# Powers on GpSimd, a new order of the opening, and feed-forward steps in halves: one transformer layer on eight cores

### What does this kernel compute?

```python
q_amp, k_amp = softplus(x @ Wq_amp.T), softplus(x @ Wk_amp.T)
q_phi, k_phi = pi * tanh(x @ Wq_phi.T), pi * tanh(x @ Wk_phi.T)
q_amp /= sqrt(mean(q_amp**2, over the head's 8) + 1e-6)      # k_amp too
scores = (q_amp*cos(q_phi) . k_amp*cos(k_phi) + q_amp*sin(q_phi) . k_amp*sin(k_phi)) / sqrt(8)
attn = softmax(causal(scores * exp(score_log_scale)))
x1 = layernorm(x + (attn @ (x @ Wv.T)) @ Wo.T)
h = butterfly(x1 @ W_exp + b_exp, up_weights)                # nine stages of pairs, 512 wide
h = butterfly(gelu(h + up_bias), down_weights)
out = layernorm(x1 + h @ W_con + b_con + down_bias)
```

### What does the change do?

The -0.5 power of the mean squares of units 0 and 1 and the two exponentials of the scales go from ScalarE to GpSimd. The opening is put in another order on every engine. GpSimd builds the matrices of the up direction first, then those of the down direction. The steps `up_turn`, `down_mid` and `down_lo` are cut in two halves each, all steps get other slots, and VectorE takes them in another order. Fewer warming products stand in the tail, and the first bias product of the second rows stands ahead of their turn.

```diff
-SPREAD_AT = ((("spread", 2), 0), (("spread", 3), 1), (("spread", 4), 7))
...
-STEPS = ((("up_lo", 0), 19), (("up_lo", 1), 20), (("up_mid", 0), 21), (("up_mid", 1), 22), (("up_turn",), 28), (("o_turn", 0), 32),
-         (("down_mid",), 34), (("attn_turn", 0), 35), (("wo", 0), 36), (("down_lo",), 37), (("x1_turn", 0), 40))
+STEPS = ((("spread", 2), 0), (("spread", 3), 1), (("spread", 4), 5), (("up_lo", 0), 7), (("up_lo", 1), 8), (("up_mid", 0), 12), (("up_mid", 1), 13),
+         (("up_turn", 0), 24), (("up_turn", 1), 25), (("down_mid", 0), 27), (("down_mid", 1), 28), (("down_lo", 0), 30), (("down_lo", 1), 31), (("o_turn", 0), 34),
+         (("attn_turn", 0), 35), (("wo", 0), 36), (("x1_turn", 0), 39))
...
-                pe.wait_ge(rms_done, 1 if u < 2 else 2)
+                if u < 2:
+                    pe.wait_ge(rms_powered, u + 1)
+                else:
+                    pe.wait_ge(rms_done, 1)
...
...
-                        pe.wait_ge(mid_ready, 1)
+                        pe.wait_ge(mid_ready, 2)
...
-                        taken(("down_mid",))
+                        pe.wait_ge(lo_ready, 2)
+                        taken(("down_mid", s[1]))
...
-                    for b in range(HB):
-                        ins = by_strips(m[:, b * D:(b + 1) * D], wide[:, 1, b, :], down_feat[:, b, :])
+                    for i in (0, 1):
+                        b = 2 * s[1] + i
+                        ins = by_strips(m[:, i * D:(i + 1) * D], wide[:, 1, b, :], down_feat[:, b, :])
...
-                    for b in range(HB):
-                        ins = by_strips(m[:, b * P:(b + 1) * P], up_feat[:, b, 0:D], ident[:, :])
+                    for i in (0, 1):
+                        ins = by_strips(m[:, i * P:(i + 1) * P], up_feat[:, 2 * s[1] + i, 0:D], ident[:, :])
...
-                    pe.wait_ge(msq_log, 1)
+                    pe.wait_ge(tanh_done, 4)
...
-                keep_warm(ps_o[:, 0, :], 10)
+                keep_warm(ps_o[:, 0, :], 5)
+                pe.matmul(y_bank(1)[:, 0:D], bias_ones[:, :], out_bias_sb[:, :], start=True, stop=False)
                 step(("x1_turn", 1))
-                keep_warm(ps_o[:, 0, :], 5)
+                keep_warm(ps_o[:, 0, :], 4)
...
             phases(0)
+            pe.wait_ge(heads_ready, 1)
+            mean_squares(0)
             amplitudes(2)
             amplitudes(3)
             amplitudes(4)
-            pe.wait_ge(heads_ready, 1)
-            pe.wait_ge(amp_sum, 1)
-            mean_squares(0)
             mean_squares(1)
             phases(1)
             pe.wait_ge(strips_ready, 1)
             pe.wait_ge(amp_sum, 2)
+            pe.wait_ge(means_taken, 2)
             spread(spread_bank(0), 0).then_inc(spread_made, 1)
             phases(2)
-            pe.wait_ge(amp_sum, 4)
             phases(3)
             pe.wait_ge(amp_sum, NU)
             phases(4)
+            for u in range(2, NU):
+                mean_squares(u)
+            pe.wait_ge(v_w_loaded, 16)
+            make_values(3)
             pe.wait_ge(flag_ready, 1)
             flag = pe.value_load(shifted[0:1, 0:1])
-            pe.wait_ge(v_w_loaded, 16)
-            make_values(3)
             pe.wait_ge(tanh_done, 1)
             make_values(0)
             make_values(4)
-            pe.wait_ge(tanh_done, 4)
-            for u in range(2, NU):
-                mean_squares(u)
+            pe.wait_ge(tanh_done, 2)
             make_values(1)
+            pe.wait_ge(tanh_done, 3)
+            make_values(2)
             pe.wait_ge(tanh_done, 5)
             spread(spread_bank(1), 1).then_inc(spread_made, 1)
-            make_values(2)
...
             soft_exp(0)
             soft_exp(1)
             soft_log(0)
+            soft_exp(2)
             soft_log(1)
-            soft_exp(2)
+            soft_exp(3)
             soft_log(2)
-            soft_exp(3)
             soft_exp(4)
-            act.wait_ge(scales_split, 1)
-            act.activation(q_scale[:, :], q_scale[:, :], ACT.Exp)
-            act.activation(head_scale[:, :], head_scale[:, :], ACT.Exp).then_inc(q_scale_exp, 1)
+            soft_log(3)
             act.wait_ge(flag_ready, 1)
             flag = act.value_load(shifted[0:1, 0:1])
-            rms_of(0)
-            soft_log(3)
             soft_log(4)
             act.preload_act_table_set(TABLE_SIN_TANH)
             for u in range(NU):
                 tanh(u)
                 sines(u)
             act.preload_act_table_set(TABLE_EXP_LN)
-            rms_of(1)
+            rms_late()
...
+            pool.memset(powers[:, :], -0.5)
+            link(pool.memset(euler[:, :], math.e))
+            def power_means(u):
+                pool.wait_ge(means_taken, u + 1)
+                c = compact[:, STRIP_AT[u]:STRIP_AT[u + 1]]
+                pool.tensor_tensor(c, c, powers[:, :], ALU.pow).then_inc(rms_powered, 1)
+            power_means(0)
             pool.wait_ge(scale_max, 1)
             link(pool.tensor_scalar(over[:, :], over[:, :], SAFE_LOG_SCALE, None, ALU.is_gt))
             pool.tensor_copy(shifted[:, :], over[:, :]).then_inc(flag_ready, 1)
             pool.tensor_scalar(head_scale[:, :], scale_sb[:, :], over[:, 0:1], None, ALU.mult)
             link(pool.tensor_scalar(under[:, :], over[:, :], 0.0, None, ALU.is_equal))
-            pool.tensor_tensor(q_scale[:, :], q_scale[:, :], under[:, :], ALU.mult).then_inc(scales_split, 1)
+            link(pool.tensor_tensor(q_scale[:, :], q_scale[:, :], under[:, :], ALU.mult))
+            pool.tensor_tensor(head_scale[:, :], euler[:, :], head_scale[:, :], ALU.pow)
+            link(pool.tensor_tensor(q_scale[:, :], euler[:, 0:1], q_scale[:, :], ALU.pow))
+            pool.tensor_scalar(head_scale[:, :], head_scale[:, :], DOWN, None, ALU.mult)
+            pool.tensor_scalar(q_scale[:, :], q_scale[:, :], Q_UP / math.sqrt(HD), None, ALU.mult).then_inc(scales_ready, 1)
+            power_means(1)
...
-                if d:
-                    ins.then_inc(ready, 1)
-                else:
-                    link(ins)
-            pool.wait_ge(q_scale_exp, 1)
-            pool.tensor_scalar(head_scale[:, :], head_scale[:, :], DOWN, None, ALU.mult)
-            pool.tensor_scalar(q_scale[:, :], q_scale[:, :], Q_UP / math.sqrt(HD), None, ALU.mult).then_inc(scales_ready, 1)
-            square(2)
+                ins.then_inc(ready, 1)
+            for u in range(2, NU):
+                square(u)
             pool.wait_ge(heads_ready, 1)
             for d in (0, 1):
                 pool.tensor_copy(lo_mat[:, d, :, :], in16[:, None, :].broadcast_to([P, HB, 16]))
                 ins = pool.tensor_copy(mid_mat[:, d, :, :], over16[:, None, :].broadcast_to([P, HB, 8]))
-            square(3)
-            square(4)
             pool.wait_ge(coef_loaded, 16 * 3)
             link(ins)
-            for i in range(LO):
-                for d in (0, 1):
+            for d in (0, 1):
+                for i in range(LO):
                     lo_stage(d, i)
-            for d in (0, 1):
                 widen(widen_lo, lo_ready, d)
-            for i in range(MID):
-                for d in (0, 1):
+                for i in range(MID):
                     mid_stage(d, i)
-            for d in (0, 1):
                 widen(widen_mid, mid_ready, d)
...
+            def take_means(u):
+                dve.wait_ge(msq_made, u + 1)
+                dve.tensor_scalar(compact[:, STRIP_AT[u]:STRIP_AT[u + 1]], mean_bank(u)[:, 0:STRIP_AT[1]], RMS_EPS, None, ALU.add).then_inc(means_taken, 1)
...
+            def take_up(s):
+                free(s, dve.tensor_copy(up_feat[:, 2 * s[1]:2 * s[1] + 2, :], full(s)[:, 0:2 * (D + 1)].rearrange("p (b f) -> p b f", b=2)))
             def take_down(s):
-                free(s, dve.tensor_copy(down_feat[:, :, :], full(s).rearrange("p (b f) -> p b f", b=HB)))
+                free(s, dve.tensor_copy(down_feat[:, 2 * s[1]:2 * s[1] + 2, :], full(s)[:, 0:2 * D].rearrange("p (b f) -> p b f", b=2)))
+            def take_turn(i):
+                free(("up_turn", i), dve.tensor_copy(up_w[:, 2 * i * P:2 * (i + 1) * P], full(("up_turn", i))[:, 0:2 * P]))
...
-                if t == 0:
-                    take_down(("down_mid",))
...
             bound(1)
             softplus(0)
             square(0)
+            bound(2)
             softplus(1)
             square(1)
-            bound(2)
+            bound(3)
+            take_means(0)
+            softplus(2)
+            bound(4)
             dve.wait_ge(scale_loaded, 32)
             dve.tensor_reduce(over[:, :], scale_sb[:, :], AXX, ALU.max).then_inc(scale_max, 1)
-            bound(3)
-            bound(4)
-            for u in (2, 3, 4):
-                softplus(u)
+            take_means(1)
+            softplus(3)
+            softplus(4)
             edges()
             normalise(0)
             half_angle(0)
             turn(0)
             split_first()
             values(3)
+            for u in (0, 4, 1):
```

(94 more changed lines are left out.)

### What did one profiled run look like?

The page is one execution under the profiler, slowest core; times in us unless marked ns, Lnnn a source line. Parts: engine busy times, 40 slices in busy tenths (PEclk is TensorE's granted clock), DMA queues, the critical chain, the costliest instruction groups (busy, mean ns, idle before and its releaser), DMA issues.

```text
span 105.2 us, 4164 instructions; the slowest of 8 cores (100.0 to 105.2 us)
## 1 busy us (share of the span) xinstructions
PE 82.7 (79%) x1621; PEld 57.5 (55%) x1621; DVE 60.0 (57%) x126; ACT 56.7 (54%) x85; POOL 41.7 (40%) x90
## 2 busy tenths in 40 slices
PE   2799773953999999899989999907999777899700
PEld 2365223642997666565555565506678546577500
DVE  5673955999169999999113793881223312333220
ACT  0414458999933698599945794900526392211300
POOL 4993058988779988879400000000000100020220
PEclk9999999999589999999999999985589999999975
DMA  1989506004430174746441000000000000000101
GB/s 13 235 196 247 181 10 220 7 3 106 102 104 0 22 202 106 207 123 167 118 106 27 6 6 0 6 0 6 0 0 6 6 3 6 0 6 0 33 11 31
DMA packets 7229, 6.91 MB, mean 66 GB/s; under 512 B 1314, under 2 KB 6308, under 8 KB 7204
## 3 DMA queue, kind: packets, MB, share of 16 engines
q1 hardware_dynamic: 6628, 6.32, 22.8%
q10 hardware_dynamic: 576, 0.27, 1.2%
HBM read 2.91 MB, written 0.13 MB: 29 GB/s over the span
## 4 chain that ended last, share of the span: by engine, by line
PE 47%; DVE 17%; issue 12%; DMA 7%; ACT 7%; SPq 3%; POOL 1%; POOLq 1%; DVEq 1%; ACTq 0%
PE ps_o L530 13%; PE ps_m L369 10%; PE ps_s L504 7%; DMA w_sb<-w_in 4%; PE ps_s L362 4%; DMA kq_words<-parts 4%; DVE hi_a L947 3%; DVE hi_b L947 3%; SPq L330 2%; ACT phase L656 2%; PE ps_m L398 2%; ACT phase L662 2%; PE ps_o L394 2%; DVE v_ext L931 2%; PE ps_o L388 1%
## 5 line engine op out<-in xcount | busy, mean ns | idle before, releaser
L687 ACT ACTIVATE prob<-ps_s 128x960 f32<-128x960 f32 (+11 forms) x42 | 34.4, 863 | 21.8 <-PE ps_s L509 21.5
L530 PE MATMUL ps_o<-prob,v_ext 128*9 128x128 f32 (+7 forms) x768 | 24.7, 248 | 1.2 <-issue 1.2
L836 POOL TENSOR_TENSOR rstd<-lnv,minus_half 128x1 f32<-128x1 f32 x4 | 2.2, 554 | 47.8 <-DVE lnv L986 47.8
L504 PE MATMUL ps_s<-kq_words 64*128 64x256 f16 (+15 forms) x256 | 15.3, 227 | 0.8 <-DMA kq_words<-parts 0.6
L530 PEld LDWEIGHTS ps_o<-prob,v_ext 128*9 128x9 f32 x768 | 12.9, 91 | 5.0 <-issue 1.3
L504 PEld LDWEIGHTS ps_s<-kq_words 64*128 64x128 f16 x256 | 6.8, 96 | 9.5 <-issue 9.2
L509 PE MATMUL ps_s<-one_hot,mask_keys 64*128 64x32 bf16 (+5 forms) x84 | 8.0, 186 | 0.7 <-issue 0.7
L362 PE MATMUL ps_s<-xT_sb,w_sb 128*128 128x512 f32 (+1 forms) x12 | 6.8, 700 | 0.7 <-DMA w_sb<-w_in 0.7
L699 ACT ACTIVATE hidT<-ps_s,up_bias_sb 128x128 f32<-128x128 f32 x8 | 2.3, 368 | 8.4 <-PE ps_s L581 4.6
L369 PE MATMUL ps_m<-ident,o_sb 128*32 128x128 f32 x64 | 3.0, 346 | 4.1 <-DVE o_sb L995 4.1
L1066 DVE COPY up_feat<-ps_m 128x258 f32<-128x258 f32 x4 | 1.7, 427 | 6.7 <-PE ps_m L369 6.7
(11 more groups left out here) (150 smaller groups left out, 167.2 us busy)
## 6 DMA issues: line engine op xcount, KB each, us to landing
kq_words<-parts SPq DMA_DIRECT2D x18, 128.0 KB, 2.5
xT_sb<-xT SPq DMA_DIRECT2D x4, 256.0 KB, 6.3
kq_words<-first_parts SPq DMA_DIRECT2D x6, 128.0 KB, 2.7
lo_sb<-lo_coef SPq DMA_DIRECT2D x1, 512.0 KB, 7.5
kq_words<-parts SPq DMA_DIRECT2D x6, 64.0 KB, 2.8
up_feat<-up_x SPq DMA_DIRECT2D x1, 258.0 KB, 3.2
w_sb<-w_in ACTq DMA_DIRECT2D x2, 128.0 KB, 4.9
down_feat<-down_x SPq DMA_DIRECT2D x1, 256.0 KB, 2.8
```

Of the source, the lines that this page charges most:

```text
L504: pe.matmul(ps_s[:, 2 * s + b, i * w:(i + 1) * w], kq[rows, sl.first + i, keys], kq[rows, sl.first + i, EDGE * kt:NQ], start=(i == 0), sto ...
L530: ins = pe.matmul(ps_o[32 * j:32 * j + VW, t, blk * P + lo - t * P:(blk + 1) * P], v_ext[:, sl.kt, h, :], prob[:, sl.n % NPROB, h % 2, col ...
L687: ins = act.activation(prob[:, sl.n % NPROB, :, 0:n], ps_s[:, 2 * s:2 * s + 2, 0:n], ACT.Exp, scale=DOWN)
```

### How fast was the old version?

| what | value |
|---|---|
| time, median of 3 runs | 105.74 us (105.47 to 106.0) |
| the profiled execution | 106.77 us, span of its slowest core 105.2 us |
| spans of the eight cores | 100.0 to 105.2 us |
| busy share PE, DVE, ACT, POOL | 79%, 57%, 54%, 40% |
| chain that ended last: PE, DVE, issue, DMA, ACT | 47%, 17%, 12%, 7%, 7% |

### Did it help?

New time over old: 1.440, so slower.

| what | before | after |
|---|---|---|
| time, median of 4 runs each | 105.87 us | 152.44 us (151.19 to 153.02) |
| ratio, 95% interval | | 1.440 (1.424 to 1.457) |
| span of the slowest core in the profile | 105.2 us | 150.8 us |
| spans of the eight cores | 100.0 to 105.2 us | 146.9 to 150.8 us |
| busy share PE, DVE, ACT, POOL | 79%, 57%, 54%, 40% | 56%, 39%, 37%, 55% |

The change makes the kernel 44% slower, 46.6 us. The forecast was 107.6 us, at most 112.5.

A forecast was written before the change was run, and what follows sets the result against it. Attention was taken as paced by TensorE and ScalarE in turn, with two large holes before and in it. Sum: 105.7 + 3.0 (opening) - 0.4 (middle) - 0.7 (tail) = 107.6 us, 8 times in 10 within 103.0 to 112.5.

The forecast's parts named there:

- The step that failed: Opening, GpSimd: two powers of 128 columns assumed at about 1.5 us each, with no row of a wide power.
- the first scores 3 us later: Opening: GpSimd's powers ahead of the flag and the squares of units 2 to 4 delay first scores by 3 us.
- The stall of 2.1 us: Opening, TensorE: unit 2's amplitudes wait 2.1 us for unit 0's square; about 1 us of the delay stays.
- The wait moves to slot 27: Middle, TensorE: the 3.44 us wait ahead of the first sums' turn becomes some 3.3 us in slot 27.
- 0.4 us had been forecast as won: Middle: sums taken in time, but a new wait in slot 27, so only about 0.4 us is won.
- The tail: End of the kernel: fewer warming products and a bias product moved off the end win 0.7 us.
- The path on which it would have ended faster: Power under 1 us, opening costs 1 us, TensorE's full clock gives 2.4 us back: near 103 us; faster by over 0.5%: 0.25.

### Why was the prediction wrong: the price of a wide power?

**The main cause.** The kernel took 152.4 us instead of 105.9 because GpSimd now raises two tiles of 128 columns to -0.5, 20.8 us each and in series, on the path to the first scores, which moved from 31.4 to 77.1 us. With products in the place of those two powers, and every order and wait kept, the kernel took 113.7 us; with all powers back on ScalarE, 109.3; and the power alone, 256 columns in one instruction of 41.27 us put into the kernel before, made that one 147.0 us. So the two wide powers are 38.7 of the 46.6 us lost.

**The step that failed.** The forecast took a power of 128 columns for "about 1.5 us", as no row had a wide one. It had a row of one column, 0.57 us, and the 1.5 us amount to reading most of that as a start-up cost. The row could not tell start-up from price per column: the plain one-column operations of the same trace took 0.19 to 0.29 us, so about 0.3 us of the 0.57 could be a price per column, and 128 of those would have been some 40 us. The product among them:

```profile
15.26 0.29 POOL L760 TENSOR_TENSOR q_scale<-q_scale,under 128x1 f32<-128x1 f32 x1
```

Measured: 0.16 us a column on 0.39 us of start. The mechanism was the forecast one (one power ahead of the flag that ScalarE waits for, both ahead of the squares that TensorE waits for), but the term was too small by a factor of 14, and the range of 103 to 112.5 us left out a possibility that the row allowed.

**A second miss: what the hand-over costs even when the operation is cheap.** The forecast had the first scores 3 us later with wide powers of 1.5 us each, and held a power under 1 us to be the way to 103 us. With products of 0.46 us in their place the first scores still stood 7.2 us later (38.6 against 31.4), and the kernel took 113.7 us, beside 106.2 and 107.2 of the kernel before on the same chip. With powers of 1.5 us each it would have been some 2 us more, an estimate from that run. The new order makes 2.7 of the 7.2 us: with all powers back on ScalarE the first scores stood at 34.1 us. The other 4.5 are the hand-over. Its mechanism was in the forecast (TensorE wants the squares of units 2 to 4 before it makes any values, and they stand behind the powers on GpSimd), but the sum had no price for the two exponentials of the scales, 2.94 and 0.55 us of GpSimd on the same path, and too little for the wait: with the products TensorE stood 5.9 us for those squares, with all powers back not at all.

**The new order of the opening.** The stall of 2.1 us that the forecast read from the rows (the amplitudes of unit 2 behind the square of unit 0) is 2.09 us in the trace of the changed kernel, and moving those mean squares back behind the amplitudes gave 1.9 us of the 2.7. The forecast let only 1 us of it through.

**The wait moves to slot 27: right, and larger.** The forecast put the old wait of 3.44 us ahead of slot 32 against a new one of 3.3 us ahead of slot 27, as VectorE's high stages of the down direction need about 5.2 us with the copies and two slots give 1.7. The trace shows 6.46 us there, and 6.30 without any power. What was left out is a gap of 3.94 us on VectorE ahead of its copy of the up turn. Only the load of the flag and the branch over the row maxima stand there, and 2.98 us of the gap come behind them; without these the wait would have been about 3.5 us, an estimate from the two numbers and close to the forecast. In the kernel before the same two stood ahead of a stretch in which VectorE waited 3.73 us for TensorE anyhow; the new order put them where TensorE waits for VectorE. That the branch is what fills the gap is read from the program order and the chain of waits; no kernel without it was run. The profiles say more: in this gap of every core, in all five kernels with the new order, one 8 KB transfer of instructions runs on one DMA queue, and where it took 0.3 to 0.6 us the gap is 3.67 to 4.04 us, where it took 2.15 us the gap is 5.4 to 5.7. So VectorE most likely waits there for the code behind the branch. Attention, from the first scores to the second sums, was 2.9 us longer (56.3 against 53.4), where 0.4 us had been forecast as won. With all powers back on ScalarE it took 57.5 us, and 51.8 with the down steps five to seven slots later and VectorE's copies of the low halves behind the first sums. So the slots, not VectorE's total, made that loss.

The chain of waits of the changed kernel, around the gap (start us, us, what):

```profile
103.32 0.71 DVE up_feat L957
...
104.18 0.54 DVEq L1089
...
104.83 2.98 issue
...
107.95 0.43 DVE up_w L1012
```

DVEq is VectorE's sequencer, and line 1089 is the load of the flag; VectorE runs nothing that the profile records in the 2.98 us of "issue" behind it.

**The tail: 0.7 us won in the forecast.** From VectorE's copy of the second sums to the last norm it took 12.5 us against 13.05, 0.5 won; 12.3 with the powers on ScalarE.

**The path on which it would have ended faster** needed a wide power under 1 us and was to end near 103 us. The products had that price, and the kernel took 113.7 us: this path was not there. Another was: with the powers on ScalarE and the down steps later the kernel ran at 102.6 and 103.3 us beside 105.0 and 105.1, with the first scores still 3 us later than in the kernel before.

### What carries over to other kernels?

Before an operation goes to an engine as a wide tile, ask for its price per column there: one row of one column gives only the sum of start and column, so bound it by taking all of that sum, less a plain operation's, for the column, and let the range hold the result. Price the small operations that move with it as well, and ask what stands behind them in the queue: here they and the wait for the squares cost 4.5 us with the wide operation almost free. Here two widths would have settled it, and ScalarE's logarithm and exponential of 256 columns (0.89 us together) beat GpSimd's power by 46 times. When a step is moved to another slot, add up on the partner engine everything between the two hand-overs, its branch and flag load included; an idle stretch may be hiding them.

### What did the runs show of the hardware?

- GpSimd's power: 0.55 us at 1 column, 2.94 at 16, 20.81 at 128, 41.27 at 256, all of 128 partitions in float32: 0.39 us + 0.16 us a column. The product of the same shape took 0.456 us at 128 columns. The Trainium skill, "GPSIMD Engine Reference", section "3.1 Elementwise — side-by-side cycle accounting", describes a software loop over the elements and gives 4497 ns for a sum of 2048 columns. An estimate from that page is 2.2 ns a column for a plain two-input operation. The trace of the kernel before has products of 512 columns (a tile with itself) at 0.84 to 1.04 us, so somewhat cheaper still, while the power's measured column costs over 70 times this estimate. With shape and engine the same, 20.81 us against 0.456, the operation decides.
- VectorE stood still around a flag load and a branch over a block that is not run: 3.94, 3.80, 3.77 and 3.98 us on the slowest core in four kernels with the new order, and 5.57 us in the one with the down steps later. Over the 40 cores of these five profiles it is 3.67 to 5.72 us, that is 3.2 to 3.7 us and the time of the one transfer of 8 KB of instructions that runs in each of these gaps (0.31 to 2.15 us). In the kernel before the same place lay in a wait of 3.73 us for TensorE.
- TensorE's granted clock fell while it waited for GpSimd: 0.90 in the first 17 us, then 0.65, 0.58 and 0.63 in the stretches to 80 us, and 0.94 behind them. The first spread took 2.04 us behind the 20 us wait, and 1.13 in the run with products, where it waited 0.23.
